# Layer-norm factors broadcast by DMA through memory in place of GpSimd's widening and four transposes

### Which function is being tuned?

```python
x = x + conv_block(_ln_c(x))          # 7x7 depthwise convolution, layer norm over channels, 64->256->64 MLP, times ls
t = _to_tokens(x)                     # (4, 16384, 64): tokens by channels
# _ffn: layer norm over the 64 channels, product with W, batch norm, recurrence
mean, var over the 64 channels;  n = (t - mean) / sqrt(var + 1e-5)
Wx = n @ W.T;  Wx = batch_norm(Wx) * gamma + beta
y_t = sigmoid(Wx_t + y_(t-1) @ V.T)   # scan over tokens
t = t + ys
```

### What was edited?

The 8 factors per partition are turned by one transpose into 8 rows of 128 (bank_t, behind the first MLP product). ScalarE copies them to SBUF between its two gelus, SyncE stores the rows (4 KB) to a scratch in memory, and in the next slot loads them back into r3_wide with a source access pattern of step 0 over the 64 channels. VectorE multiplies by that tile from SBUF in the slot after. The product with W so runs 8 blocks behind rather than 6, the ring of residual tiles grows from 4 to 6, the loop's body from 4 slots to 12, and the drain from 7 slots to 8. The last 6 blocks keep the old way. The arena's tiles move; ScalarE waits for the end of the convolution's sums before its first block.

```diff
+T_RING = 6
+UNROLL = 12
+WIDE_FROM = BLOCKS - 6
+        r_dram = nc.dram_tensor("r_dram", [4, 2 * BT, P], F32).ap()
-        LAST = BLOCKS + 7
-        LOOP_FROM, LOOP_TO = 12, BLOCKS
+        LAST = BLOCKS + 8
+        LOOP_FROM, LOOP_TO = 12, 60
 def wx_block(u):
-            if has(u):
-                return u - 6
-            return u - 7 if u != BLOCKS else -1
+            return u - 8
 SyncE:
+                n = u - 7
+                if has(n) and by_dma(n):
+                    kk = (k - 7) % 2
+                    if isinstance(u, int) and past(u, BLOCKS):
+                        sp.wait_ge(t_normed, n - 1)
+                    sp.wait_ge(r_stored[kk], rounds(u, k, 7) + 16)
+                    row = r_dram[(k - 7) % 4, 0:1]
+                    source = bass.AP(tensor=row.tensor, offset=row.offset, ap=[[BT * P, 2], [0, C], [1, BLOCK]])
+                    sp.dma_start(r3_wide[:, kk, :], source).then_inc(r_in[kk], 16)
...
+                n = u - 6
+                if has(n) and by_dma(n):
+                    kk = (k - 6) % 2
+                    sp.wait_ge(r_kept, n + 1)
+                    sp.dma_start(r_dram[(k - 6) % 4], r_rows[0:2 * BT, kk, :]).then_inc(r_stored[kk], 16)
 GpSimd:
+                    if by_dma(n):
+                        pool.tensor_tensor(r.rearrange("p (g t) -> p t g", g=2),
+                                           t_var[:, (k - 5) % 4, :].rearrange("p (t g) -> p t g", g=2),
+                                           half[:].rearrange("p (t g) -> p t g", g=2), ALU.pow).then_inc(r_ready, 1)
 ScalarE:
+            act.wait_ge(conv_summed, NP * GROUPS - 1)
+                def keep_r(n, kk):
+                    if has(n) and by_dma(n):
+                        act.wait_ge(r_turned, n + 1)
+                        if past(n, 2):
+                            act.wait_ge(r_stored[kk], rounds(u, k, 6))
+                        nc.scalar.activation(r_rows[0:2 * BT, kk, :], bank_t[0:2 * BT, 0:P], ACT.Copy).then_inc(r_kept, 1)
                     gelu(n, k - 2, 0)
+                keep_r(u - 6, (k - 6) % 2)
+                if has(n):
                     gelu(n, k - 2, 1)
 VectorE:
-                        dve.wait_ge(r_turned, n + 1)
+                        if by_dma(n):
+                            dve.wait_ge(r_in[kk], rounds(u, k, 8) + 16)
+                        else:
+                            dve.wait_ge(r_turned, n + 1)
-                        dve.tensor_tensor(t_norm[:, ring(n, k, 2), :], t_tile[:, ring(n, k, 4), :], bank[:],
-                                          ALU.mult).then_inc(t_normed, 1)
+                        dve.tensor_tensor(t_norm[:, kk, :], t_tile[:, ring(n, k, T_RING), :],
+                                          r3_wide[:, kk, :] if by_dma(n) else bank[:], ALU.mult).then_inc(t_normed, 1)
 TensorE:
+            def turn_rows(n, statistics):
+                pe.wait_ge(r_ready, n + 1)
+                if has(statistics):
+                    pe.wait_ge(t_squared, statistics + 1)
+                pe.transpose(bank_t[0:2 * BT, 0:P], t_r[:, n % 4, :], ident[:]).then_inc(r_turned, 1)
 turn_block:
-                if has(factors):
-                    pe.wait_ge(t_normed, factors + 1)
+                if has(factors) and by_dma(factors):
+                    pe.wait_ge(r_kept, factors + 1)
 blocks:
-                if has(n):
-                    turn_factors(n, ring(n, k, 2), bank_y if drains(u) else bank_t, u - 5)
+                if has(u - 6) and by_dma(u - 6):
+                    turn_rows(u - 6, u - 5)
+                if has(n) and not by_dma(n):
+                    turn_factors(n, n % 2, bank_y)
```

More of the change, by code:

```diff
@@ L152, in build @@
         x_tile = arena[:, 0:4 * BLOCK].rearrange("p (k n) -> p k n", k=4)
[L153 to L156, removed]
+        t_tile = arena[:, 4 * BLOCK:10 * BLOCK].rearrange("p (k n) -> p k n", k=T_RING)
+        hidden = arena[:, 10 * BLOCK:18 * BLOCK].rearrange("p (k q n) -> p k q n", k=2, q=2)
+        t_norm = arena[:, 18 * BLOCK:20 * BLOCK].rearrange("p (k n) -> p k n", k=2)
+        r_rows = arena[:, 21 * BLOCK:22 * BLOCK].rearrange("p (k n) -> p k n", k=4)
+        r3_wide = arena[:, 22 * BLOCK:24 * BLOCK].rearrange("p (k n) -> p k n", k=2)
         y_t = sb("y_t", [P, 2, BLOCK])
@@ L216, in build @@
         y_scaled = arena[:, raw_from:raw_from + 2 * BLOCK].rearrange("p (k n) -> p k n", k=2)
-        t_square = arena[:, square2_at:square2_at + BLOCK]
+        t_square = arena[:, 20 * BLOCK:21 * BLOCK]
         bank_y = pb("bank_y", 512)
@@ L252, in build @@
         pool_step, r_ready, r_turned, t_normed = sem("pool_step"), sem("r_ready"), sem("r_turned"), sem("t_normed")
+        r_kept, r_stored, r_in = sem("r_kept"), [sem(f"r_stored{k}") for k in range(2)], [sem(f"r_in{k}") for k in range(2)]
         wx_done, wx_seen, wx_kept = sem("wx_done"), sem("wx_seen"), sem("wx_kept")
@@ L278, in wx_block, with rounds, by_dma @@
         def wx_block(u):
-            if has(u):
-                return u - 6
-            return u - 7 if u != BLOCKS else -1
+            return u - 8
+        def rounds(u, k, lag):
+            return (u - k) * 8 + (k - lag) // 2 * 16
+        def by_dma(n):
+            return not isinstance(n, int) or 0 <= n < WIDE_FROM
         def drains(u):
@@ L288, in ring @@
         def ring(n, k, size):
-            return (n if isinstance(n, int) else k - 6) % size
+            return (n if isinstance(n, int) else k - 8) % size
         def slots(eng, body):
@@ L295, in slots @@
                 body(u, u)
-            with rolled(eng, LOOP_FROM, LOOP_TO, 4) as i:
-                for k in range(4):
+            with rolled(eng, LOOP_FROM, LOOP_TO, UNROLL) as i:
+                for k in range(UNROLL):
                     body(i + k, k)
@@ L426, in blocks @@
                     sp.wait_ge(t_ready, n + 1)
-                    sp.dma_start(t_blocks[n // TILE_BLOCKS, n % TILE_BLOCKS], t_tile[:, k % 4, :]).then_inc(
+                    sp.dma_start(t_blocks[n // TILE_BLOCKS, n % TILE_BLOCKS], t_tile[:, (k - 4) % T_RING, :]).then_inc(
                         t_stored[k % 4], 16)
+                n = u - 6
[3 more added lines that the diff above has]
+                    sp.dma_start(r_dram[(k - 6) % 4], r_rows[0:2 * BT, kk, :]).then_inc(r_stored[kk], 16)
             slots(sp, blocks)
@@ L534, in blocks @@
                     pool.wait_ge(t_var_ready, n + 1)
[L535 to L539, removed]
+                    reused(pool, r_turned, n, 4)
+                    if by_dma(n):
[3 more added lines that the diff above has]
+                    else:
+                        pool.tensor_tensor(r, t_var[:, (k - 5) % 4, :], half[:], ALU.pow).then_inc(pool_step, 1)
+                        pool.wait_ge(pool_step, n - WIDE_FROM + 3)
+                        pool.wait_ge(t_normed, n - 1)
+                        pool.wait_ge(r_turned, n - 1)
+                        pool.tensor_tensor(wide(r3_wide[:, (k - 5) % 2, :]), widen(r), widen(ones[:]), ALU.mult).then_inc(
+                            r_ready, 1)
             slots(pool, blocks)
@@ L558, in factors @@
                     pool.tensor_tensor(t_r[:, 0, :], t_var[:, 0, :], half[:], ALU.pow).then_inc(pool_step, 1)
-                    pool.wait_ge(pool_step, n + (BLOCKS + 3))
+                    pool.wait_ge(pool_step, n + (BLOCKS - WIDE_FROM + 3))
                     reused(pool, re_rt, n, 1)
@@ L955, in normalise @@
                     if has(n):
-                        dve.wait_ge(r_turned, n + 1)
+                        kk = ring(n, k, 2)
+                        if by_dma(n):
+                            dve.wait_ge(r_in[kk], rounds(u, k, 8) + 16)
+                        else:
+                            dve.wait_ge(r_turned, n + 1)
                         reused(dve, wx_done, n, 2)
-                        dve.tensor_tensor(t_norm[:, ring(n, k, 2), :], t_tile[:, ring(n, k, 4), :], bank[:],
-                                          ALU.mult).then_inc(t_normed, 1)
+                        dve.tensor_tensor(t_norm[:, kk, :], t_tile[:, ring(n, k, T_RING), :],
+                                          r3_wide[:, kk, :] if by_dma(n) else bank[:], ALU.mult).then_inc(t_normed, 1)
                 if drains(u):
@@ L991, in blocks @@
                     dve.wait_ge(x_tile_in[kk], (n // 4) * 16 + 16)
[L992 to L996, removed]
+                    reused(dve, t_turned, n, T_RING)
+                    reused(dve, t_normed, n, T_RING)
+                    if past(n, T_RING):
+                        dve.wait_ge(t_stored[(k - 3 - T_RING) % 4], (n - 2) // 4 * 16)
+                    dve.scalar_tensor_tensor(t_tile[:, (k - 3) % T_RING, :], bank_o[:], lsb2_col, x_tile[:, kk, :], ALU.add,
                                              ALU.add).then_inc(t_ready, 1)
@@ L1244, in up, with turn_factors @@
                 last.then_inc(up_done, 1)
-            def turn_factors(n, kk, bank, statistics):
+            def turn_rows(n, statistics):
```

(7 more changed lines are left out.)

### What does the profiler show before the change?

One profiled execution on the slowest core, in us unless ns is written; L12 is line 12 of the kernel. 1 busy time (PEld: TensorE's weight loads), 2 busy tenths in 40 slices (PEclk: granted clock), 3 DMA queues, 4 the chain that ended last, 5 costly groups with the idle time before them and its releaser, 6 DMA issues.

```text
span 804.0 us, 16914 instructions
## 1 busy us (share of the span) xinstructions
PE 708.3 (88%) x5791; PEld 393.6 (49%) x5791; DVE 648.8 (81%) x1036; ACT 463.8 (58%) x703; POOL 225.1 (28%) x160
## 2 busy tenths in 40 slices
PE   7679998698989999999999999999999679999900
PEld 6447885367753444444444444444443256566500
DVE  5899989979887777777777777777776778888898
ACT  5444554144467666666666666666666557777800
POOL 2000000000002444344433444334443500069700
PEclk9879999699999999999999999999999979999955
DMA  9767555255533222222223222232222070039985
GB/s 382 294 217 267 149 162 149 73 160 161 161 121 105 81 79 79 98 87 79 79 84 98 82 79 79 84 100 79 79 79 79 28 287 1 0 130 358 340 347 209
DMA packets 43123, 112.68 MB, mean 140 GB/s; under 512 B 6744, under 2 KB 6872, under 8 KB 42296
## 3 DMA queue, kind: packets, MB, share of 16 engines
q1 hardware_dynamic: 43064, 111.82, 41.4%
HBM read 71.86 MB, written 33.55 MB: 131 GB/s over the span
## 4 chain that ended last, share of the span: by engine, by line
PE 75%; DVE 15%; issue 3%; DMA 3%; ACT 2%; SPq 1%; DVEq 0%; ACTq 0%
PE bank_h L1242 15%; PE bank_o L1267 14%; PE bank_h L1158 11%; PE bank_h L1311 10%; PE bank_w L1260 8%; PE bank_t L1253 4%; PE bank_y L1230 3%; PE bank_t L1222 3%; PE bank_h L1171 3%; DVE arena L752 2%; DVE arena L339 2%; DVE field L339 2%; DVE field L770 2%; PE bank_o L1181 2%; DVE bank_h L1029 1%
## 5 line engine op out<-in xcount | busy, mean ns | idle before, releaser
L535 POOL TENSOR_TENSOR t_r<-t_var,half 128x8 f32<-128x8 f32 x64 | 104.7, 1636 | 457.0 <-DVE t_var L945 457.0
L653 ACT ACTIVATE arena<-bank_h,b_all 128x1024 f32<-128x1024 f32 x128 | 135.5, 1119 | 0.0
L1242 PE MATMUL bank_h<-y_t,w_c 64*64 64x512 f32 x1024 | 124.8, 602 | 0.8 <-ACT arena L653 0.8
L1267 PE MATMUL bank_o<-arena,w_s 128*64 128x512 f32 x512 | 124.0, 605 | 0.3 <-ACT arena L653 0.3
L669 ACT ACTIVATE arena<-bank_t 128x512 f32<-128x512 f32 x64 | 38.3, 598 | 134.8 <-DVE t_sum L965 134.6
L996 DVE SCALAR_TENSOR_TENSOR arena<-bank_o,cols,arena 128x512 f32<-128x512 f32 x64 | 48.1, 751 | 81.8 <-PE bank_o L1267 81.7
L1158 PE MATMUL bank_h<-field,arena 64*64 64x256 f32 x1536 | 100.2, 399 | 14.9 <-issue 8.0
L1029 DVE SCALAR_TENSOR_TENSOR bank_h<-field,bn,bank_h 128x256 f32<-128x256 f32 (+1 forms) x228 | 94.5, 463 | 18.0 <-PE bank_h L1311 15.0
L595 ACT ACTIVATE field<-bank_h 128x512 f32<-128x512 f32 (+1 forms) x64 | 38.3, 598 | 101.9 <-PE bank_h L1171 101.5
L1158 PEld LDWEIGHTS bank_h<-field,arena 64*64 64x64 f32 x1536 | 70.5, 141 | 36.5 <-issue 17.3
L683 ACT ACTIVATE field<-bank_w 128x512 f32 (+1 forms) x64 | 73.1, 1142 | 12.2 <-DVE bn_parts L1001 12.2
(11 more groups left out here) (157 smaller groups left out, 1060.3 us busy)
## 6 DMA issues: line engine op xcount, KB each, us to landing
arena<-in_x_blocks SPq DMA_DIRECT2D x64, 256.0 KB, 2.9
t_dram<-arena SPq DMA_DIRECT2D x64, 256.0 KB, 2.9
arena<-in_taps SPq DMA_DIRECT2D x48, 320.0 KB, 4.8
field<-in_xa SPq DMA_DIRECT2D x6, 2080.0 KB, 15.4
arena<-t_dram SPq DMA_DIRECT2D x24, 512.0 KB, 5.5
out<-arena SPq DMA_DIRECT2D x24, 512.0 KB, 4.0
tap_last<-in_taps SPq DMA_DIRECT2D x16, 320.0 KB, 4.3
field<-in_xa SPq DMA_DIRECT2D x8, 520.0 KB, 6.0
```

The source lines that it names most:

```text
L535: pool.tensor_tensor(r, t_var[:, (k - 5) % 4, :], half[:], ALU.pow).then_inc(pool_step, 1)
L653: nc.scalar.activation(hidden[:, kk % 2, q, :], bank_h[q][:], ACT.Gelu_apprx_tanh, bias=b1_all[:, q:q + 1]).then_inc(gelu_done, 1)
L1242: last = pe.matmul(bank_h[q][op, g * BLOCK:(g + 1) * BLOCK], w1_c[gp, q * P + o * C:q * P + (o + 1) * C], y_t[gp, kk, :], start=True, stop ...
L1267: last = pe.matmul(bank_o[g * C:(g + 1) * C, :], w2_s[:, q, :], hidden[:, kk, q, g * BLOCK:(g + 1) * BLOCK], start=(q == 0), stop=(q == 1))
```

### How long did it take before?

| | before |
|---|---|
| time, median of 3 runs | 805.14 us (802.87 to 807.97) |
| the profiled execution, time and span | 805.81 us, 804.0 us |
| TensorE busy | 708.3 us, 88% |
| VectorE busy | 648.8 us, 81% |
| ScalarE busy | 463.8 us, 58% |
| GpSimd busy | 225.1 us, 28% |
| from 400 to 500 us, TensorE | busy 100.00 of 100.00 us, granted clock 1.00 |
| from 400 to 500 us, VectorE, ScalarE, GpSimd busy | 75.25, 64.80, 42.66 us |

### Did it help?

The kernel now needs 16.1% more time.

| | before | after |
|---|---|---|
| time, median | 804.15 us (802.87 to 807.97) | 935.59 us (932.48 to 936.29) |
| ratio, 95% interval | 1 | 1.1613 (1.1581 to 1.1645) |
| profiled execution, span | 804.0 us | 934.2 us |

The change makes the kernel 16% slower: 131 us more where 16 us less was forecast. The first 238 us, up to the block stage, have nearly the same busy times in both traces (TensorE 199.47 and 200.51 us). The loss lies in the block stage: VectorE's aggregate for the batch norm, right behind it, starts at 777.1 us in place of 645.9, 131.2 us later.

What follows compares the result with a forecast made beforehand. The prediction took TensorE's chain of waits, 6.26 us a slot, to bound the block stage. From 805 us it took 22 for transposes and added 4 for the drain and 2 for the loop body: 789 us, range 781 to 803.

Steps and rivals of the forecast that it cites:

- The failed step: Block stage, factors: two slots, some 11 us, for a store and a load; a 256 KB transfer lands in 2.9 us.
- The way to the other side: Block stage: broadcast load (64 same-row reads) or longer loops stall chain 0.8 us a slot, about 823 us; chance slower 0.11.
- What TensorE saves: TensorE, block stage: four transposes (0.59 us) become one (0.2 us), saving about 0.39 us in 58 slots, 22 us.
- ScalarE's copy: ScalarE, between its two gelus: an 8x128 copy, estimated at 0.3 us, seems to fit beside 2.13 us idle a slot.
- Drain and loop body: Serial drain: two more multiplies by W, 4 us charged given a lighter start; loop body three times as long, 2 us.

### Why was the prediction wrong?

The forecast was 789 us (781 to 803); the change gave 935.59 us against 804.15, a ratio of 1.161 (1.158 to 1.165).

- **The cause.** The broadcast load has the access pattern [2 images][64 copies][512 columns], and the chip served it with 2 of the 16 DMA engines, as the traffic of the trace shows: 51 GB/s where plain transfers reach 420 to 430, for 64 rows of 84 ns, 5.4 us, on each of the two. The 4 KB store of the next factors was issued 1.2 us later into the same queue, waited there behind the load and landed after 7.4 us; the next load waited for that store, and the store after it waited in SyncE's list for that load to be issued (its rows were ready at 450.75 us, it was issued at 454.79). Load, store and issue thus made a loop of 8.5 to 8.6 us a slot, where TensorE needs 5.9; 2.6 us in 58 slots are 151. With the load cut into two of 64 copies each, and nothing else changed but the count that its reader waits for, the kernel took 783.51 us, ratio 0.973 (0.970 to 0.976) to the kernel before: so the 152 us between the two forms come from the form of this one load.
- **The failed step.** The prediction gave the factors "two slots, some 11 us, for a store and a load" and took 2.9 us for the load, the landing time of a plain transfer of 256 KB. It landed 7.75 us after its issue; as two loads of 128 KB, each with 64 copies outermost, the same bytes landed in 3.0. And the prediction asked only if the latency fits ahead of the reader, not if the queue can take the load once a slot: the store that the next load needs went through the same two engines. The Trainium skill has the rule, on its page "DMA: Bandwidth & Descriptors", section "Rules for kernel authors": a small outermost dimension confines the whole DMA to at most that many engines. The trace agrees, with an eighth of the full rate.
- **The way to the other side.** The prediction named the broadcast load, but for the wrong reason (64 reads of the same row) and at a third of its size: a stall of 0.8 us a slot, 823 us. That sum doesn't come out either: 0.8 us in 58 slots are 46 us, which put on 789 make 835. The repeated reads cost nothing that can be seen: the form with two loads makes them all and keeps TensorE busy for 100.00 us of the 100 from 400 to 500 us. The real stall was 2.6 to 2.7 us a slot (8.5 to 8.6 less 5.88).
- **What TensorE saves: right.** Four transposes of 0.59 us became one of 0.20 us. With the wide loads the slot was 5.88 us against 6.26, 0.38 us for each of 58 blocks, 22 us; the estimate was 0.39 and 22.
- **ScalarE's copy: right.** 0.25 us measured, 0.3 estimated, and no TensorE idle time behind it where the load was wide.
- **Drain and loop body: too dear.** 6 us were charged. In the form with two loads, the stretch from the end of the last first-MLP product to the batch norm's aggregate went from 24.4 to 25.4 us (645.9 less 621.50; 624.0 less 598.57), against two products with W, 2.1 us, missing at the start. The aggregate came 21.9 us earlier, all of the 22 us, so the tripled loop body cost nothing that can be seen.

How the loss is divided: with the narrow load kept but its store issued by ScalarE, in the other queue, the kernel took 827.76 us (one run) and the store landed in 4.3 us. Of the 152 us, 108 us are the store's place behind the load, in SyncE's list and in its queue together, and 44 us the load's own width. With the narrow load added to the kernel before, where nobody reads it, the kernel took 810.32 us (one run) against 805.72. There the block transfers were queued behind it too, but no engine needed one of them within a slot, and the tiles held ahead took up their delay until VectorE waited once, 2.1 us, for the landing of a block's store near the end. In those conditions the narrow load was nearly free.

### What carries over to other kernels?

Read the outermost dimension of both sides of every DMA before you cost it: if it is small, as in [2][64 copies][row], cut the transfer into one DMA for each of those few, so that each has a wide outermost dimension. Here that took the kernel from 935.59 to 783.51 us. The landing time of a plain transfer of the same size (2.9 us here) is no price for such a broadcast (7.75 us). When a DMA is put in a queue once a slot, cost its occupancy of the busiest engine as well as its latency, and follow which later transfers stand behind it, in its queue and in the list of the engine that issues it, and who waits for them.

### What did the runs show that was not expected?

- Block transfers that land in 12.7 us rather than 2.9 left TensorE's slot at 6.26 us in the kernel before: the later landing of these DMAs, issued well ahead, held TensorE up nowhere in the loop. Some 3.3 us of the 12.7 went by in SyncE's issuing of the store, which took 0.35 us before.
- With the narrow load added to the kernel before, SyncE's loads followed each other at 6.45 to 6.5 us, by the chain's 12.9 to 13.0 us for two, over the 6.26 us of a slot. That is a backlog of 0.2 us a slot. SyncE issued its last block store at 644.9 us in place of 630.5. The tiles held ahead took up the backlog until, near the end, VectorE waited once for the landing of such a store, 2.1 us; in a longer stage more such waits should follow, which no run shows.
- In the kernel after, TensorE's granted clock was 0.90 of 2.4 GHz from 400 to 500 us, and 1.00 before. After the 2.65 us of idle time ahead of 453.57 the two products with W took 2.07 us; after 0.94 us of it, at 444.98, they took 1.12. The granted clock was 0.50, the 1.2 GHz level, from 453.5 to 455.5 us, and 1.00, the 2.4 GHz level, from 445 to 446 us. It isn't what sets the slot: TensorE still stood idle for 1.00 us ahead of its next product with W, at 462.16. With the store in the other queue the stretch from 400 to 500 us kept a clock of 1.00 with TensorE busy for 89.79 us of it.
